# Two-head attention on eight cores: the last eight groups in slots of two

**Profiler page.** The page is one execution under the profiler, slowest core; times in us unless marked ns, Lnnn a source line. Parts: engine busy times, 40 slices in busy tenths (PEclk is TensorE's granted clock), DMA queues, the critical chain, the costliest instruction groups (busy, mean ns, idle before and its releaser), DMA issues.

```text
span 418.9 us, 13514 instructions; the slowest of 8 cores (415.6 to 418.9 us)
## 1 busy us (share of the span) xinstructions
PE 406.6 (97%) x4828; PEld 358.4 (86%) x4828; DVE 360.6 (86%) x818; ACT 296.9 (71%) x1342; POOL 300.7 (72%) x581
## 2 busy tenths in 40 slices
PE   8899899999999999999999999999999999999996
PEld 7777788898988898988988889988998898777885
DVE  1889889989899898989889888998989998677786
ACT  4936777666687766678776667876667876577893
POOL 4915787777877777787767788777778777566672
PEclk9999999999999999999999999999999999999999
DMA  7446675677686766768775677866667754555554
GB/s 176 119 104 131 152 177 140 173 166 164 175 195 189 174 150 143 191 171 202 185 155 153 146 195 180 200 170 158 165 145 187 190 149 130 132 150 153 143 173 166
DMA packets 105012, 68.26 MB, mean 163 GB/s; under 512 B 71921, under 2 KB 88562, under 8 KB 104946
## 3 DMA queue, kind: packets, MB, share of 16 engines
q1 hardware_dynamic: 104946, 67.40, 64.5%
HBM read 17.04 MB, written 16.78 MB: 81 GB/s over the span
## 4 chain that ended last, share of the span: by engine, by line
PE 81%; DVE 11%; DMA 3%; ACT 3%; issue 1%; SPq 0%; POOL 0%; POOLq 0%; DVEq 0%
PE qk_bank L668 10%; PE s_banks L705 7%; PE o_bank L750 7%; PE t_banks L726 6%; PE qk_bank L669 6%; PE qk_bank L670 6%; PE vru_banks L750 6%; PE t_banks L705 5%; PE s_banks L726 5%; PE vru_banks L685 4%; DVE qk L467 4%; PE vru_banks L686 4%; PE vru_banks L687 4%; ACT attn L394 3%; DVE vr L483 2%; DMA qk<-qk 2%
## 5 line engine op out<-in xcount | busy, mean ns | idle before, releaser
L328 POOL TENSOR_SCALAR attn<-attn,row_inv,unary 128x128 f32<-128x128 f32 x504 | 218.1, 449 | 95.6 <-DVE row_inv L502 91.0
L394 ACT ACTIVATE attn<-s_banks,neg_max 128x128 f32<-128x128 f32 x256 | 90.0, 380 | 78.9 <-DVE neg_max L496 78.9
L467 DVE TENSOR_TENSOR qk<-qk_bank,offset 128x512 f32<-128x512 f32 x128 | 87.9, 686 | 18.8 <-PE qk_bank L670 16.0
L317 POOL TENSOR_TENSOR x_lo<-x_in,x_hi 128x512 fp32r<-128x512 f32 x64 | 80.6, 1280 | 14.2 <-ACT x_hi L370 14.2
L394 ACT ACTIVATE attn<-t_banks,neg_max 128x128 f32<-128x128 f32 x216 | 76.8, 426 | 0.5 <-DVE neg_max L496 0.5
L483 DVE TENSOR_TENSOR vr<-vru_banks,bvru 128x512 f32<-128x512 f32 x92 | 63.2, 687 | 6.5 <-PE vru_banks L687 5.0
L668 PE MATMUL qk_bank<-x_hi,wqk_lo 128*128 128x512 f32 x128 | 62.5, 489 | 2.0 <-DVE qk L467 0.4
L394 ACT ACTIVATION_READ_ACCUMULATOR attn<-t_banks,neg_max 128x1 f32 x216 | 57.8, 267 | 0.0
L685 PE MATMUL vru_banks<-wvru_hi,x_lo 128*128 128x258 f32 x184 | 54.2, 294 | 2.6 <-DVE u_logit L489 2.1
L394 ACT ACTIVATION_READ_ACCUMULATOR attn<-s_banks,neg_max 128x1 f32 x256 | 56.2, 220 | 0.0
L686 PE MATMUL vru_banks<-wvru_lo,x_hi 128*128 128x258 f32 x184 | 52.4, 285 | 0.0
(11 more groups left out here) (94 smaller groups left out, 813.5 us busy)
## 6 DMA issues: line engine op xcount, KB each, us to landing
x_in<-x SPq DMA_DIRECT2D x64, 256.0 KB, 4.9
qk<-qk SPq DMA_DIRECT2D x128, 128.0 KB, 3.1
out<-o_sb SPq DMA_DIRECT2D x64, 256.0 KB, 4.3
v<-vr SPq DMA_DIRECT2D x124, 128.0 KB, 4.3
v<-vr SPq DMA_DIRECT2D x8, 64.0 KB, 2.9
o_sb<-w_vru SPq DMA_DIRECT2D x1, 129.0 KB, 2.4
wqk<-w_qk SPq DMA_DIRECT2D x1, 128.0 KB, 4.8
o_sb<-b_vru SPq DMA_DIRECT2D x1, 1.0 KB
```

Source lines behind the costliest of these rows:

```text
L317: nc.gpsimd.tensor_tensor(x_lo[:, a % SPLIT_RING, :, :], x_in[:, a % X_RING, :, :], x_hi[:, a % SPLIT_RING, :, :].bitcast(F32), ALU.subtra ...
L328: last = nc.gpsimd.tensor_scalar(attn[:, c % ATTN_RING, g, b, :], attn[:, c % ATTN_RING, g, b, :], row_inv[:, c % ROW_RING, g, b:b + 1], u ...
L394: last = nc.scalar.activation(attn[:, c % ATTN_RING, g, b, :], score_banks(c)[:, g * BANK + b * N:g * BANK + (b + 1) * N], ACT.Exp, bias=n ...
L467: nc.vector.tensor_tensor(qk[:, s % QK_RING, which, :, 0:NH + 1:2, :].rearrange("p b g f -> p g b f"), qk_bank[:, :].rearrange("p (b g f) ...
```

**Starting point.**

| what | value |
|---|---|
| time, median of 3 | 419.41 us (419.23 to 420.0) |
| span of the profiled execution, slowest core | 418.9 us |
| busy: TensorE / weight loads / VectorE / ScalarE / GpSimd | 97% / 86% / 86% / 71% / 72% |
| TensorE's share of the chain that ended last | 81% |
| 370 to 400 us, of 30: TensorE / VectorE / ScalarE / GpSimd busy | 29.41 / 21.49 / 23.53 / 21.22 us |
| first scores of the single slots start | 359.30 us |
| first scores of the last stage start | 399.45 us |
| crossing of keys or queries (128 KB), issue to landing, median | 3.1 us; 2.8 us from 340 to 400 us |
| mean granted TensorE clock on this core | 0.998 |

**Reference program.**

```python
unary = x @ unary_w.T + unary_b                       # x: (2048, 128, 128), two heads
unary_weight = softmax(unary, axis=1).reshape(bs * 2, -1, 1)
query, key, value = (x @ w.T + b for each).reshape(bs * 2, 128, 64)
mu_query = query - query.mean(axis=1, keepdims=True)  # keys likewise
pair_weight = softmax(einsum('bnd,bmd->bnm', mu_query, mu_key) / sqrt(64), axis=2)
out = ((unary_weight + pair_weight) @ value).reshape(bs, -1, 128) + x @ res_w.T + res_b
```

**Change tried.** The eight slots of one group become four slots of two groups, in the order of the earlier slots without their values. Scores stay in `s_banks` and `t_banks` but for group 62's, odd groups' transposes up to group 57 stay in `s_banks`; keys of these groups are projected into the second bank of `vru_banks`, queries into `qk_bank`. The small transposes of the token softmax use `o_bank` instead of `t_banks`. Orders of all engines and the waits follow.

```diff
--- before.py
+++ after.py
@@ -144,7 +144,7 @@
 
         def span_bank(s):
 
-            return o_bank if 0 <= s < SINGLE else t_banks[:, 0:BANK]
+            return o_bank if s >= 0 else t_banks[:, 0:BANK]
 
         def logits_turned(s):
...
@@ -186,19 +185,23 @@
 
             if c % 2 == 1:
                 return s_banks
-            return vru_banks if late(c) else t_banks
+            return vru_banks if c == GROUPS - 2 else t_banks
 
         def turn_banks(d):
 
             if d in (GROUPS - 3, GROUPS - 1):
                 return vru_banks
-            return s_banks if d % 2 == 1 and d < SINGLE - 5 else t_banks
+            return s_banks if d % 2 == 1 and d < GROUPS - 5 else t_banks
 
         def output_bank(d):
 
             if d >= GROUPS - 6:
                 return o_bank if d % 2 == 1 else qk_bank
-            return first_value_bank if d % 2 == 1 and d < SINGLE - 7 else o_bank
+            return first_value_bank if d % 2 == 1 and d < GROUPS - 7 else o_bank
+
+        def project_bank(s, which):
+
+            return vru_banks[:, BANK:2 * BANK] if s >= SINGLE and which == KEY else qk_bank
 
         def shared(c):
...
@@ -434,13 +436,16 @@
                     attn_t_copy(s - 4, 0)
                     attn_t_copy(s - 4, 1)
 
-            for s in range(SINGLE, GROUPS):
-                if s % SPAN == 1:
-                    token_exponentials(s)
-                exponentials(s - 3, 0)
-                exponentials(s - 3, 1)
+            for s in range(SINGLE, GROUPS, 2):
+                for c in (s - 3, s - 2):
+                    exponentials(c, 0)
+                    exponentials(c, 1)
                 attn_t_copy(s - 5, 0)
                 attn_t_copy(s - 5, 1)
+                if s == SINGLE:
+                    token_exponentials(s)
+                attn_t_copy(s - 4, 0)
+                attn_t_copy(s - 4, 1)
 
             for c in (GROUPS - 3, GROUPS - 2, GROUPS - 1):
                 exponentials(c, 0)
...
@@ -466,7 +471,7 @@
                 dve.wait_ge(qk_ready, 2 * s + which + 1)
                 nc.vector.tensor_tensor(
                     qk[:, s % QK_RING, which, :, 0:NH + 1:2, :].rearrange("p b g f -> p g b f"),
-                    qk_bank[:, :].rearrange("p (b g f) -> p g b f", b=GROUP, g=NH),
+                    project_bank(s, which)[:, :].rearrange("p (b g f) -> p g b f", b=GROUP, g=NH),
                     offset[:, s // SPAN % 2, which, :, lanes(s)].unsqueeze(3).broadcast_to([A, NH, GROUP, FH]),
                     ALU.add).then_inc(qk_copied, 1)
...
@@ -607,20 +612,26 @@
                 if j == 0:
                     token_weights(s)
 
-            for s in range(SINGLE, GROUPS):
-                j, c, d = s % SPAN, s - 3, s - 7
-                if j == 1:
+            for s in range(SINGLE, GROUPS, 2):
+                ca, cb = s - 3, s - 2
+                maxima(ca)
+                maxima(cb)
+                inverse(ca, 0)
+                output(s - 7)
+                output(s - 6)
+                centre(s, QUERY)
+                inverse(ca, 1)
+                if s == SINGLE:
                     token_maxima(s)
-                if j == 3:
+                if s == SINGLE + 2:
                     token_weights_copy(s)
-                maxima(c)
-                centre(s, QUERY)
-                inverse(c, 0)
-                output(d)
-                inverse(c, 1)
                 centre(s, KEY)
-                if j == 1:
+                inverse(cb, 0)
+                centre(s + 1, QUERY)
+                inverse(cb, 1)
+                if s == SINGLE:
                     token_weights(s)
+                centre(s + 1, KEY)
 
             a, b, c, d = range(GROUPS - 4, GROUPS)
             maxima(b)
...
@@ -661,13 +672,18 @@
 
             def project(s, which):
 
-                wait(pe, qk_copied, 2 * s + which)
+                if s < SINGLE or (s, which) == (SINGLE, QUERY):
+                    wait(pe, qk_copied, 2 * s + which)
+                elif (s, which) == (SINGLE, KEY):
+                    pe.wait_ge(vru_copied, 2 * GROUPS)
+                else:
+                    pe.wait_ge(qk_copied, 2 * s + which - 1)
                 if s == 0 and which == QUERY:
                     pe.wait_ge(bvru_ready, 1)
                 hi, lo = (part[:, s % SPLIT_RING, :, :].rearrange("p b f -> p (b f)") for part in (x_hi, x_lo))
-                nc.tensor.matmul(qk_bank[:, :], wqk_lo[:, which, :], hi, start=True, stop=False)
-                nc.tensor.matmul(qk_bank[:, :], wqk_hi[:, which, :], lo, start=False, stop=False)
-                nc.tensor.matmul(qk_bank[:, :], wqk_hi[:, which, :], hi, start=False, stop=True).then_inc(qk_ready, 1)
+                nc.tensor.matmul(project_bank(s, which)[:, :], wqk_lo[:, which, :], hi, start=True, stop=False)
+                nc.tensor.matmul(project_bank(s, which)[:, :], wqk_hi[:, which, :], lo, start=False, stop=False)
+                nc.tensor.matmul(project_bank(s, which)[:, :], wqk_hi[:, which, :], hi, start=False, stop=True).then_inc(qk_ready, 1)
 
             def values(u, pair):
                 wait(pe, lo_ready, u + 1)
...
@@ -691,8 +707,11 @@
                 pe.wait_ge(qk_crossed[c % QK_RING], 2 * DMA * (c // QK_RING + 1))
 
                 wait(pe, exp_done, 2 * (c - 1))
-                if c % 2 == 0 and late(c):
-                    pe.wait_ge(vru_copied, 2 * GROUPS)
+                if c % 2 == 1 and SINGLE - 1 <= c < GROUPS - 2:
+                    wait_copied(pe, c - 4, 1)
+                if c == GROUPS - 2:
+                    pe.wait_ge(o_copied, GROUPS - 8)
+                    pe.wait_ge(qk_copied, 2 * GROUPS)
                 elif c % 2 == 1:
                     pe.wait_ge(vru_copied, min(2 * (c + 2 + SPAN) + 1, 2 * GROUPS))
                 elif c >= 4:
...
@@ -710,12 +729,10 @@
                 shares = max(0, d - (GROUPS - SHARED) + 1)
                 pe.wait_ge(attn_ready, 2 * d + 2 - shares)
                 wait(pe, attn_share_ready, shares)
-                if d < SINGLE - 5:
+                if d < GROUPS - 5:
                     pe.wait_ge(exp_done, 2 * (d + 3))
                 elif d < GROUPS - 3:
                     wait_copied(pe, d - 1, pair)
-                    if pair == 0:
-                        first_bank_read(d + 5)
                 elif d == GROUPS - 3:
                     pe.wait_ge(exp_done, 2 * (GROUPS - 1))
                 else:
...
@@ -727,19 +744,12 @@
                                                    ident[:, :])
                 last.then_inc(attn_t_ready, 1)
 
-            def first_bank_read(s):
-
-                if exists(s) and s % SPAN == 1:
-                    pe.wait_ge(u_exp_done, 2 * span(s))
-                if exists(s) and s % SPAN == 3:
-                    pe.wait_ge(unary_copied, span(s))
-
             def weighted(d):
                 pe.wait_ge(v_crossed[(d + 1) // 2 % (V_RING // 2)], NH * NH * DMA * ((d + 1) // V_RING + 1))
 
-                wait(pe, o_copied, d if SINGLE - 7 <= d < GROUPS - 6 else d - 1)
+                wait(pe, o_copied, d if d == GROUPS - 7 else d - 1)
                 if output_bank(d) is first_value_bank:
-                    pe.wait_ge(vru_copied, 2 * (d + 7 + SPAN))
+                    pe.wait_ge(vru_copied, min(2 * (d + 7 + SPAN), 2 * GROUPS))
                 if output_bank(d) is qk_bank:
                     pe.wait_ge(qk_copied, 2 * GROUPS)
                 for b in range(GROUP):
...
@@ -831,23 +841,31 @@
                 project(s + 1, KEY)
                 values(ub, 1)
 
-            for s in range(SINGLE, GROUPS):
-                j, t = s % SPAN, s - 5
+            for s in range(SINGLE, GROUPS, 2):
                 scores(s - 3)
-                project(s, QUERY)
+                scores(s - 2)
+                weighted(s - 7)
                 if s == SINGLE:
                     pe.wait_ge(offset_ready, span(s))
-                weighted(s - 7)
-                turn_attn(t, 0)
-                turn_attn(t, 1)
+                if s == SINGLE + 2:
+                    pe.wait_ge(u_exp_done, 2 * span(s))
+                if s == SINGLE + 4:
+                    pe.wait_ge(unary_copied, span(s))
+                weighted(s - 6)
+                project(s, QUERY)
+                turn_attn(s - 5, 0)
+                turn_attn(s - 5, 1)
+                if s <= SINGLE + 2:
+                    wait(pe, o_copied, s - 5)
+                if s == SINGLE:
+                    turn_logits(s)
+                if s == SINGLE + 2:
+                    turn_token_weights(s)
                 project(s, KEY)
-                if j == 0:
-                    pe.wait_ge(vru_copied, 2 * GROUPS)
-                    wait_copied(pe, t, 0)
-                    turn_logits(s)
-                if j == 2:
-                    wait_copied(pe, t, 0)
-                    turn_token_weights(s)
+                project(s + 1, QUERY)
+                turn_attn(s - 4, 0)
+                turn_attn(s - 4, 1)
```

(41 more changed lines are left out.)

**Forecast.** TensorE was taken to bound the kernel, latency being the danger: four pairs at 9.3 to 9.6 us plus up to 0.7 us for token steps give 37.5 to 39 us against 40.15, hence 417.3 us, range 416.2 to 419.0.

**After the run.** Run time stayed within half a per cent, up by 0.49%.

The changed kernel takes 421.17 us (median of 6, 420.56 to 422.33) against 419.44 us of the kernel before in the same runs: ratio 1.0049, 95% interval 1.0038 to 1.006. It is slower by 1.7 us, and I had forecast 417.3 us. A repetition on another occasion gave 421.24 against 419.29 us, ratio 1.005 (1.0036 to 1.0063). Some executions fall in a slower state of the chip in which a whole die has a lower clock; times, ratios and intervals here are of the others alone, and a ratio need not be exactly the quotient of the two medians.

The account below looks back on a forecast made before the run.

Parts of the forecast that it names:

- The two idle times before the token transposes: TensorE's 0.56 us before the transposed logits and 0.59 us before the transposed token weights: both go, token steps using the output bank.
- TensorE's own work: Matmuls of a double slot: six changes between kinds of matmul instead of eight, so 9.0 us per pair instead of 9.58.
- ScalarE's loop: Scores through both groups' exponentials (7.45 us) to the second attention transpose, then about 1.8 us: closes at 9.3 us.
- The loop through the keys: Centred keys ready about 7.4 us into the slot, crossing landed about 3.1 us later; second scores want them at 10.3 us.
- The same landing time in every slot: Key crossings of the four double slots: one landing time, about 3.1 us after the keys are ready, used for all pairs.
- The strongest way to the other side: Crossings compete with two stores issued just before, land 1 us later; pairs take 10.4 us, 421.5 us; slower overall: 0.08.
- The clock: TensorE's granted clock in the four double slots: the prediction has no term for it and names no change.

**Why the prediction was wrong.**

The forecast was a gain, 417.3 us (416.2 to 419.0), and the kernel took 421.17 us, 1.7 us more than before.

**The main cause: in each of the four double slots but the first, the second scores wait for keys that have not yet crossed between the halves of the partitions.** TensorE stood idle there for 1.95 to 2.53, 0.84 to 0.91 and 0.89 to 1.21 us, on all eight cores. With the even groups' crossings left out, and nothing else, there was no such wait, the slots took 9.47 us, the stretch from the first scores of the four slots to those of the last stage 37.9 instead of 40.75 to 43.96 us (40.15 before), and the kernel 417.95 us against 420.5 us of the kernel before, ratio 0.994. With all work done and only the first key projection of a slot (and VectorE's centring of these keys) moved forward, it took 419.71 against 420.5 us, ratio 0.9974 where the changed kernel has 1.0049. The single slots of before never waited there, as the scores came three slots after the projection.

**Half of what the waits cost comes from one crossing that landed late.** On core 2, whose clock stayed full, the waits cost 2.9 us (40.75 minus 37.9), of them 2.1 us in the second slot. The crossing it waits for took 4.1 to 4.7 us, since a packet of instructions was fetched during it. With 64 instructions added at the start of TensorE's program, so that the packet came earlier, it took 2.7 to 2.9 us, that wait fell to 0.6 us, and the stretch to 39.4 to 39.6 us, 0.6 us under the kernel before: by the stretch alone the double slots would then have gained, though less than forecast.

**A second cost, on top of the first: TensorE's clock.** After the longest wait the granted clock fell to 0.50 (1.2 GHz) for 5.6 us on core 0 of the profiled run, and the second slot took 14.72 us against 11.55 us on core 2, which waited 2.10 us and kept its clock. The Trainium skill, "TensorE: Matmul & The Clock Gate", section "What's actually happening", has the same two states, the lower one following idle time; the trace agrees as to the states, and shows cores with nearly the same idle time on either side (1.95 us and the clock fell, 2.25 us and it stayed). Over ten runs of the changed kernel 38 of 80 core spans had a mean clock under 0.998; they average 418.7 us and the other 42 417.0 us, and in all ten the slowest core was one of the 38. In 26 runs of the kernel before it was 13 of 208 spans. As the slowest core counts, nearly every run pays for this.

Step by step:

- *The two idle times before the token transposes go away.* Right: no wait is left there.
- *TensorE's own work drops from 9.58 to 9.0 us a pair, and ScalarE's loop closes the slot at 9.3 us.* Right in kind, 0.2 us too low: without the crossing wait the slot is 9.47 us, with a last wait of 0.33 us for ScalarE's exponentials. The gain named was there to be had: 40.15 minus 37.9 us is 2.2 us.
- *The loop through the keys: ready 7.4 us into the slot, landed 3.1 us later, 9.3 to 9.6 us a pair.* This is the step that failed: the landing was put too short, and so the loop. The crossing is two DMAs issued 0.64 us apart, and the second lands 2.8 us after its own issue: 3.4 us and not 3.1, even undisturbed. From the second scores of the third slot to those of the fourth on core 0, 6.4 us pass to the first issue, then 3.4 us to the landing, 9.9 us in all with the start of the scores; the slots take 9.86 and 9.92 us, more than the 9.58 us of two single slots. I had counted one landing time and forgotten the second issue.
- *The same landing time in every slot.* Wrong for the first, and the larger part of the miss: its crossing was issued 7.8 us into the slot and took 4.1 to 4.7 us, as told above. The trace of the kernel before could have warned: 24 of the 64 second halves there landed after 4.0 to 5.2 us, all with such a packet during them, and the median of 2.8 us hid them.
- *The strongest way to the other side: stores issued just before slow the crossings by 1 us, 421.5 us.* The time was near and the waiting engine right; the named culprit was not. With values and stores issued after the crossings, the second slot's wait was 2.0 to 3.3 us, no shorter. I had given it too small a chance: two loops that close within 0.3 us of each other, with a DMA in one of them, do not deserve 0.78 for a gain.
- *The clock.* Not in the sum at all, though a range that allowed for an idle TensorE should have held it: it cost 1.5 to 3 us on five of eight cores of the profiled run.

The stretch as the runs have it: 40.15 us before, minus 2.2 for the double slots, plus 2.9 for the waits (core 2), plus 1.5 to 3 us on cores whose clock fell.

**What to carry to other kernels.**

When a loop is shortened, a transfer that used to have a slot's slack can set the new period: sum that loop with every issue of the transfer, and ask what a wait there does to TensorE's clock. If the loop closes near the new slot length, start its producer first: here a projection and its centring moved up by one stage turned a loss of 0.5% into a gain of 0.3% (interval 0.07 to 0.45%). Take a transfer's latest landings and not its median: those that have slack now may be the ones waited for after the change. Moving the competing transfers away can cost far more (435.47 against 420.5 us) when a small ring of buffers depends on them.

**What the runs showed of the hardware.**

- One packet of instructions during a crossing of 2 x 128 KB delayed its last part by 1.3 to 1.9 us (landing 4.1 to 4.7 instead of 2.8 us), on eight of eight cores; with the packet moved it did so on none. In the kernel before and two profiles of the changed kernel all 40 second halves of a crossing with a packet 1.0 to 2.0 us after their issue landed after 4.0 us or more, and none of the other 152 did. By the page of the kernel before, 39 such packets hold 0.64 MB, 16 KB each. The Trainium skill, "Runtime: NRT & Kernel Launch", section "Instruction fetch mechanics", says that the sequencer streams its program through a DMA queue of its own in blocks of 16 KiB, 256 instructions, at a cost that is mostly hidden; the size agrees with the trace, and so, nearly, does the count (39 packets for 9656 matmuls and weight loads), and here the cost was not hidden. That it is TensorE's program that this queue carries is inferred: 64 instructions more at the start of that program moved the packets and made them 40. How the packet holds the crossing back was not shown; that it occupied one DMA engine for about 1.4 us is an estimate from its 8.7% share of 16 engines over 1 us.
- The slower crossings of 3.8 and 4.3 us that remained on cores 4 and 2 with the keys projected early have another cause, which stays open: no packet of instructions came during them. Two stores had been issued just before and were in flight, but so they were on the other cores.
- Waits on a semaphore that is already up are not free in number: 128 of them at the start of TensorE's program put off its first matmul from 1.65 to 8.51 us. What in them takes the time was not looked into.
